# Graph network kernel: two adds of the node stage move from TensorE's identity matmuls to VectorE

**Profiler page.** One profiled execution on the slowest core, in us unless ns is written; L12 is line 12 of the kernel. 1 busy time (PEld: TensorE's weight loads), 2 busy tenths in 40 slices (PEclk: granted clock), 3 DMA queues, 4 the chain that ended last, 5 costly groups with the idle time before them and its releaser, 6 DMA issues.

```text
span 2088.2 us, 17732 instructions
## 1 busy us (share of the span) xinstructions
PE 1154.2 (55%) x4882; PEld 726.7 (35%) x4882; DVE 1305.6 (63%) x2408; ACT 872.7 (42%) x1821; POOL 1452.2 (70%) x1394
## 2 busy tenths in 40 slices
PE   3747767676633554455445155455555431677776
PEld 1313333332313444444444122222222211555555
DVE  5787888878754666656666245555555552566675
ACT  3635767675612434443444244444444410232222
POOL 5777777777417777777776277777777747877770
PEclk9978999999965555555555566666666655788777
DMA  6333444444221344434443312122222123454441
GB/s 194 85 83 84 122 105 125 107 129 107 65 66 26 94 112 112 111 92 100 112 112 89 98 31 39 31 39 39 40 39 40 30 50 92 108 128 120 121 124 52
DMA packets 243233, 180.27 MB, mean 86 GB/s; under 512 B 145172, under 2 KB 221282, under 8 KB 243034
## 3 DMA queue, kind: packets, MB, share of 16 engines
q1 hardware_dynamic: 176786, 139.46, 22.7%
q0 software_dynamic: 63664, 39.59, 12.7%
q10 hardware_dynamic: 2696, 0.23, 0.1%
HBM read 80.38 MB, written 102.37 MB: 88 GB/s over the span
## 4 chain that ended last, share of the span: by engine, by line
POOL 42%; issue 17%; PE 14%; DVE 14%; ACT 9%; DMA 4%; DVEq 0%; SPq 0%; ACTq 0%; POOLq 0%
POOL got L604 19%; POOL scratch L604 19%; PE ps_m L767 5%; ACT sign_out L957 5%; POOL arena L686 4%; PE ps_m L894 3%; ACT rows L985 2%; PE ps_hist L717 2%; DVE arena L1256 2%; DVE scanned L1418 2%; DVE prod_both L1432 2%; DMA arena<-group_sums,gidx 1%; DVE part_sum L1439 1%; PE ps_hist L718 1%; ACT keep L976 1%
## 5 line engine op out<-in xcount | busy, mean ns | idle before, releaser
L604 POOL DMA_INDIRECT x_src<-in_x,src_i x392 | 403.2, 1028 | 144.6 <-issue 126.5
L604 POOL DMA_INDIRECT got<-group_sums,last_of_src x392 | 400.7, 1022 | 126.2 <-issue 124.3
L604 POOL DMA_INDIRECT scratch<-group_sums,last_of_src x392 | 391.4, 999 | 124.7 <-issue 124.1
L767 PE MATMUL ps_m<-w,turned 128*128 128x512 f32 (+1 forms) x616 | 368.0, 711 | 73.6 <-DVE prod_both L1432 50.8
L957 ACT ACTIVATE sign_out<-ps_hist,arena 128x392 f16<-128x392 f32 x392 | 226.7, 583 | 201.7 <-PE ps_hist L718 199.1
L686 POOL DMA_INDIRECT arena<-group_sums,gidx x200 | 249.0, 1245 | 67.0 <-issue 59.2
L1418 DVE TENSOR_TENSOR_SCAN scanned<-keep,group_part 128x240 f32<-128x240 bf16 (+1 forms) x448 | 259.0, 645 | 19.0 <-ACT rows L985 10.7
L812 PE MATMUL ps_turn<-ident,prod_both 128*128 128x128 f32 x224 | 60.9, 428 | 298.6 <-DVE prod_both L1583 298.6
L985 ACT ACTIVATE rows<-scanned 128x952 f32<-128x952 f32 (+2 forms) x84 | 190.6, 2269 | 33.3 <-DVE scanned L1418 33.3
L717 PE MATMUL ps_hist<-key_hi,arena 128*128 128x392 f16 x392 | 134.7, 344 | 98.1 <-ACT sign_out L957 54.0
L757 PE MATMUL ps_turn<-ident,padded 128*128 128x128 f32 x224 | 49.4, 360 | 251.0 <-DVE padded L1651 246.9
(11 more groups left out here) (222 smaller groups left out, 2186.2 us busy)
## 6 DMA issues: line engine op xcount, KB each, us to landing
group_sums<-rows SPq DMA_DIRECT2D x56, 896.0 KB
group_sums<-rows SPq DMA_DIRECT2D x56, 476.0 KB, 4.5
arena<-edge_src SPq DMA_DIRECT2D x28, 896.0 KB, 4.4
group_sums<-rows SPq DMA_DIRECT2D x28, 448.0 KB
x_src<-in_x,src_i POOLq DMA_INDIRECT x392
got<-group_sums,last_of_src POOLq DMA_INDIRECT x392
scratch<-group_sums,last_of_src POOLq DMA_INDIRECT x392
x_src<-in_x SPq DMA_DIRECT2D x20, 280.0 KB
```

What stands on the lines that cost most here:

```text
L604: pool.indirect_dma_start(out=to[:, t, :], out_offset=None, in_=table, in_offset=bass.IndirectOffsetOnAxis(ap=of[:, k * K + t:k * K + t + ...
L767: mm = pe.matmul(ps_msg[g % 2][:, cols * t:cols * (t + at_once)], turns[:, g * P:(g + 1) * P], w[:, t:t + at_once, :], start=True, stop=True)
```

**Timings so far.**

| | before |
|---|---|
| median of 3 runs | 2095.39 us (2092.11 to 2097.5) |
| the profiled execution's own time, its span | 2090.01 us, 2088.2 us |
| TensorE matmuls busy | 1154.2 us (55%) |
| VectorE busy | 1305.6 us (63%) |
| ScalarE busy | 872.7 us (42%) |
| GpSimd busy | 1452.2 us (70%) |
| node stage: gathers (L686), 200 in number | first start 1728.8 us, last start 2040.9 us |
| DMA issue to landing of a gather there | median 3.9 us |

**Reference program.**

```python
def _layernorm(x, axis=-1, eps=1e-05):
    m = jnp.mean(x, axis=axis, keepdims=True)
    v = jnp.var(x, axis=axis, keepdims=True)
    return (x - m) / jnp.sqrt(v + eps)

def _L0_gnn_ref(feat, efeat, W_e, b_e, bias, src, dst):
    ew = (efeat @ W_e + b_e).reshape(E, in_f, out_f)
    msg = jnp.einsum('ei,eio->eo', feat[src], ew)
    summed = jax.ops.segment_sum(msg, dst, num_segments=N)
    cnt = jax.ops.segment_sum(jnp.ones((E,), feat.dtype), dst, num_segments=N)
    return summed / jnp.maximum(cnt, 1.0)[:, None] + bias

def _rgcn_layer(x, src, dst, edge_type, W, root, bias):
    out = x @ root + bias
    x_src = x[src]
    for r in range(W.shape[0]):
        mask = (edge_type == r).astype(x.dtype)
        s = jax.ops.segment_sum(x_src * mask[:, None], dst, num_segments=x.shape[0])
        cnt = jax.ops.segment_sum(mask, dst, num_segments=x.shape[0])
        out = out + (s / jnp.clip(cnt, 1.0)[:, None]) @ W[r]
    return out

x = _layernorm(x + _L0_gnn_ref(x, ...))                               # x1
h = jax.nn.relu(_rgcn_layer(x, ..., W1, root1, b1))
x = _layernorm(x + _rgcn_layer(h, ..., W2, root2, b2))                # the output
```

**Modification.** x1 plus the third layer's sums, and on top of them b2, are now two VectorE adds into a new buffer zz, placed behind the first two adds of a chunk; the read of ps_y adds zz in place of the bias. The four identity matmuls are gone, and each root2 product now starts its own accumulation. D["z"], which frees x1n and the gathers' buffer, is now given by VectorE; TensorE's wait on D["w"] moves to the root2 products.

```diff
--- before.py
+++ after.py
@@ -308,7 +308,7 @@
         ht = dense(P, T4 * NPART)
         x1t = dense(P, T8 * NPART)
         xn = [dense(NPART, DC * FEAT, FEAT) for _ in range(2)]
-        vv, cc1, x1n, cc2, res, qq = ([dense(NPART, DC * FEAT, FEAT) for _ in range(2)] for _ in range(6))
+        vv, cc1, x1n, zz, cc2, res, qq = ([dense(NPART, DC * FEAT, FEAT) for _ in range(2)] for _ in range(7))
         ww = dense(NPART, DC * FEAT, FEAT)
         dst_ = {n: dense(NPART, DC) for n in ("1sum", "1ss", "1dev", "1inv", "2sum", "2ss", "2dev")}
         inv2 = [dense(NPART, DC) for _ in range(2)]
@@ -402,7 +402,7 @@
 
 
         D = layer_sems("d", "v stat1 center1 q1 ss1 std1 x1 x1t x1t_sb h_mm h ht ht_sb y z w sum2 center2 q2 ss2 std2"
-                       " inv2 result", "out x_in")
+                       " inv2 result zsum", "out x_in")
         D["in"] = [sem(f"ld_in{s}") for s in range(4)]
 
 
@@ -895,25 +895,15 @@
                                            x1t[:, m * NPART:(m + 1) * NPART],
                                            wr1[:, :, :].rearrange("p c f -> p (c f)"), start=True, stop=True)
                         mm.then_inc(D["h_mm"], 1)
-                if not static or 2 <= k <= DCHUNKS + 1:
-                    above(pe, D["w"], k - 2)
-                    sums2 = nr[(s + 2) % 4][:, :, AT[2]:AT[2] + SLOTS[2]]
-                    for a, b in ((0, 8), (8, DG)):
-                        cols = ps_y[:, 64 * a:64 * b]
-                        pe.matmul(cols, idn, x1n[s % 2][:, GRP * a:GRP * b, :].rearrange("p c f -> p (c f)"),
-                                  start=True, stop=False)
-                        mm = pe.matmul(cols.rearrange("p (c f) -> p c f", c=b - a), idn, sums2[:, a:b, :],
-                                       start=False, stop=False)
-                    mm.then_inc(D["z"], 1)
                 if not static or k < DCHUNKS:
                     turn_x1(0)
                     turn_x1(1)
                 if not static or 2 <= k <= DCHUNKS + 1:
+                    above(pe, D["w"], k - 2)
                     above(pe, D["ht_sb"], 3 * (k - 1))
                     for m in range(T4):
                         mm = pe.matmul(ps_y[:, 64 * m:64 * m + 64], ht[:, m * NPART:(m + 1) * NPART],
-                                       wr2[:, :, :].rearrange("p c f -> p (c f)"), start=False,
-                                       stop=m in (7, T4 - 1))
+                                       wr2[:, :, :].rearrange("p c f -> p (c f)"), start=True, stop=True)
                     mm.then_inc(D["y"], 1)
                 if second:
                     for g in range(3):
@@ -1694,6 +1684,14 @@
                     above(dve, D["stat1"], 3 * k + 1)
                     dve.tensor_tensor(vv[s % 2], vv[s % 2], over_rows(bias_row[0:NPART, 0:FEAT], DC, FEAT), ALU.add) \
                         .then_inc(D["v"], 1)
+                if not static or 2 <= k <= DCHUNKS + 1:
+                    above(dve, D["w"], k - 3)
+                    above(dve, D["x1"], k - 1)
+                    dve.tensor_tensor(grouped(zz[s % 2]), grouped(x1n[s % 2]), views((s + 2) % 4)[2],
+                                      ALU.add).then_inc(D["zsum"], 1)
+                    above(dve, D["zsum"], k - 1)
+                    dve.tensor_tensor(zz[s % 2], zz[s % 2], over_rows(bias_row[0:NPART, FEAT + HID:], DC, FEAT),
+                                      ALU.add).then_inc(D["z"], 1)
                 if first:
                     above(dve, D["v"], k + 1)
                     dve.tensor_reduce(dst_["1sum"], vv[s % 2], AX.X, ALU.add).then_inc(D["stat1"], 1)
@@ -1703,11 +1701,11 @@
                     dve.scalar_tensor_tensor(cc1[s % 2], over_last(dst_["1sum"], FEAT), -1.0 / FEAT, vv[s % 2],
                                              ALU.mult, ALU.add).then_inc(D["center1"], 1)
                 if second:
+                    above(dve, D["z"], k - 2)
                     above(dve, D["y"], k - 2)
                     above(dve, D["center2"], k - 3)
                     dve.tensor_tensor(ww, ps_y.rearrange("p (c f) -> p c f", f=FEAT),
-                                      over_rows(bias_row[0:NPART, FEAT + HID:], DC, FEAT), ALU.add) \
-                        .then_inc(D["w"], 1)
+                                      zz[(s + 1) % 2], ALU.add).then_inc(D["w"], 1)
                 if third:
                     above(dve, D["q2"], k - 3)
                     dve.tensor_reduce(dst_["2ss"], qq[1], AX.X, ALU.add).then_inc(D["ss2"], 1)
```

**After the run.** The kernel needs nearly the same time, 0.26% less.

The changed kernel takes 2090.12 us (median of 20 runs, 2085.02 to 2095.23) against 2095.74 us of the kernel before in the same comparison (20 runs): ratio 0.9974, 95% interval 0.9965 to 0.9982. That is 5.6 us less, or 0.26%.

The account below looks back on a forecast made before the run. With GpSimd's gathers alone setting the node stage's pace, it summed 5.5 us (waits and VectorE's lateness) + 2.2 + 1.7 + 1 in the drain to 10.4 us saved, forecasting 2085.5 us, range 2079 to 2093.

Parts of the forecast that it names:

- the gathers alone set the pace: Node stage: VectorE's round shrinks by about 3 us below GpSimd's, so 2.2 us times 20 chunks can't be gained.
- 5 us of GpSimd's waits for TensorE: Node stage: GpSimd's idle time put down to the identity matmuls, 5.1 us over 154 gathers, was to go.
- the 4.6 us per chunk: VectorE's wait at the x1 multiply for the identity matmuls; the two adds, 1.65 us per chunk, were to fit in it.
- The prediction's way to the other side: Adds ahead of the statistics on VectorE's in-order chain cost 20 x 1.65 = 33 us if gathers slow; slower by over 0.3%: 0.06.
- an earlier x1 multiply: Drain behind the last gather: the x1 multiply was to come about 2.2 us earlier.
- the second group of identity matmuls: Drain through TensorE behind the last gather: dropping this group was to free about 1.7 us.
- the third: Drain: of the third identity group perhaps 1 us is left, as ScalarE's bias-and-ReLU pass and its successors must end anyway.
- VectorE's late start: 0.5 us in which VectorE was late, expected to go along with GpSimd's waits.

**Why the prediction was right within its range and wrong in one of its two halves.**

The main cause of the measured 5.6 us is the drain: from VectorE's start of the last chunk to the end the kernel took 42.55 us before and 35.85 us after, 6.7 us less, as TensorE no longer has the identity matmuls ahead of its last products; the gathers' stage ahead of it took 312.1 us before and 313.4 us after. The drain repeats in the other kernels: 42.2 to 42.7 us in the three that have the identity matmuls in every turn, 35.7 to 35.9 us in the three that have two VectorE instructions in their place.

The prediction was 2085.5 us, 10.2 us below the 2095.7 us of the kernel before in the final comparison and 9.9 us below the 2095.39 us it started from; 2090.12 us were measured, inside the stated range of 2079 to 2093, but within 0.3% of before, to which it had given a chance of 0.24. (Its own terms add up to 10.4 us, which would be 2085.0 us.)

**What set the pace.** It said that GpSimd's gathers and a loop of TensorE and VectorE turn at nearly the same speed, and that with the identity matmuls gone the gathers alone set the pace. Right: after the change VectorE waited for a gather's landing at the head of all 20 rounds (95.8 us), before at 11 (49.0 us), and GpSimd had no wait for TensorE left. With the two-input VectorE instructions of the node stage replaced by single-input ones, which made the gathers quicker, the kernel with identity matmuls made GpSimd wait 11.4 us for TensorE and the one without them not at all.

**The step that failed.** It took 5 us of GpSimd's waits for TensorE as time that the gathers' stage would gain. The stage lost 1.3 us. The gaps between gathers fell by 3.7 us only, since each of the eight waits that make up the 5.1 us holds the usual gap of 0.30 us, which stays. And the gathers' busy time rose by 4.9 us, from 249.0 to 253.9. The cause is that a gather which begins while VectorE runs an instruction with two SBUF tensors as inputs is held until that instruction ends (its start shifts to about 0.1 us before that end). By the timelines, 28 of the 200 gathers took over 1.25 us before and 60 after, each of them begun beside such an instruction; the others took 1.19 to 1.20 us on average. With every such instruction of the node stage replaced by one of the same length with a single input, all 200 gathers took 1.18 to 1.22 us, the stage 298.0 us in place of 313.4, and the kernel 2072.01 us. It is the inputs and not the size of the output: the 25 gathers that began while VectorE wrote as many elements from one tensor in PSUM and one in SBUF all took 1.18 to 1.21 us.

The Trainium skill, SBUF — State Buffer, section Who interferes with whom, says that a VectorE instruction with two SBUF inputs contends with a GpSimd instruction that reads SBUF, and that one with a single SBUF input, outside certain modes, doesn't. The runs agree for a gather, which reads its row numbers (gidx) from SBUF: 238.6 us of gathers with single inputs, 253.9 us with the real instructions.

**Why it came with the change.** Not because of the two new adds alone: with them left out, the gathers were busy 255.3 us. Each kernel without the identity matmuls that kept its two-input instructions had 253 to 256 us, each with them 249 to 251. In the kernel before, one signal, the end of the identity matmuls (L905), released both the waiting GpSimd and VectorE's x1 multiply, as its timeline shows:

```profile
1899.39 1.20 POOL L686 DMA_INDIRECT arena<-group_sums,gidx  x1 [0.30 <-PE ps_hist L905]
1899.45 0.82 DVE L1730 TENSOR_TENSOR x_src<-x_src 125x640 f32<-125x640 f32 x1 [4.07 <-PE ps_hist L905]
```

The gather started just ahead of the two-input multiply and lost nothing. That this fixed step between the two engines is what kept the hits down to 28 is read from the traces, and no run changed the step alone. It doesn't carry to every kernel: with the two adds put into the kernel before, which keeps the identity matmuls, 53 gathers took over 1.25 us (250.9 us busy in all). It is shown that the hits are the cost, and not why they are as many as they are.

**The price of the adds.** It said that VectorE would take the two adds, 1.65 us per chunk, out of the 4.6 us per chunk in which it waited for the identity matmuls, and so put them at nothing. That was wrong as a mechanism: with the adds put into the kernel before, a round took 17.0 to 17.3 us in place of some 15.8, and the kernel 2113.52 us, 20 us more. They stand ahead of the centering, for which ScalarE's square waits, behind which in ScalarE's order stands the bias-and-ReLU pass that TensorE's turn needs. In the changed kernel they cost nothing in the gathers' stage (313.4 us with them, 314.4 us without), as the loop had lost its 2.2 us identity group at the same time and the gathers were slower than the rest. In the drain they did cost: with the two adds left out it took 33.4 us in place of 35.9, with two sums over one tensor in their place 35.7, so they took 2.5 us there as time of VectorE. The prediction's way to the other side, adds paid at every turn for 33 us and a kernel near 2115 us (its terms add up to 2118), is near to what the kernel before with the adds showed, but its reason (slower gathers beside a busier VectorE) is not the one.

**The drain.** It gave 4.9 us (2.2 for an earlier x1 multiply, 1.7 for the second group of identity matmuls and 1 for the third), and 0.5 us for VectorE's late start. The start came 0.3 us sooner behind the last gather (4.36 us after its start in place of 4.70), and the drain itself gave 6.7. The x1 multiply came 2.2 us earlier, as said, but that the number fits is in part luck: its wait for the identity matmuls, 3.87 us, went whole but for 0.20 us, and the two adds ahead of it took 1.5 us of that back. The second identity group was worth 2.16 us, where 1.7 was said. Of the third, 1.27 us showed at the start of the last root2 group and 0.57 was lost behind it to the adds' share of VectorE, so 0.7 remained where 1 was said. The rest, 1.6 us, goes with a quicker TensorE: the last root1 group of ten matmuls took 3.46 us before, at a granted clock of 0.60, and 2.39 us after, at 1.00, and the root2 group ahead of it 3.36 and 2.30 us, of which 0.57 us showed. Both kernels had a stretch of lower clock. Before, it was 0.76, 0.80 and 0.60 from 2050 to 2056.7, 2062.4 and 2068 us, in which TensorE was busy 6.07 of 6.7, 4.16 of 5.7 and 5.53 of 5.6 us; after, it was 0.56 from 2056 to 2061 us, with TensorE busy 4.72 of 5 us, and 1.00 from there on. The prediction had no term for the clock, and the change alone doesn't decide it: the ten matmuls took 3.58 us in the kernel with identity matmuls and single-input VectorE instructions, but 2.39 us in two others with identity groups in the turns ahead, the one with the change in the last two turns only and the kernel before with the adds put in. What sets it stays open. With the change made only in the last two turns the drain took 38.4 us, so these two give 4.2 us; the other 2.5 us are put down to the earlier x1 multiply, which no run shows alone.

In sum, the stage that 5 us were expected of gave -1.3, the late start 0.3 and the drain 6.7: 5.7 us between the two profiled stretches, 5.6 us between the medians. That the total still fell inside the range owes something to luck: the stage and the late start gave 6.5 us less than said, and the drain 1.8 us more, of which 1.6 is TensorE's speed.

**What to carry to other kernels.**

A wait seen on the pacing engine is not a gain until it is known what the engine does next: subtract the gap that stays anyway, and look at which of its instructions are long and what ran when they began. Beside a GpSimd that issues indirect gathers, count the VectorE instructions with two SBUF inputs; here they held the gathers for 15 us of 313 (253.9 against 238.6), more than the whole change was worth. An engine's idle time pays for an added instruction only if the wait comes behind that instruction in the engine's order and no other engine waits for what stands between the two; the place of the wait tells, not its length.

**What the runs showed of the hardware.**

A gather that began while VectorE ran an instruction with two SBUF inputs took 1.20 us and, on top, the time from 0.1 us behind its own start to the end of VectorE's instruction; this gives all but 3 of the 200 durations of the changed kernel within 0.08 us. Those 3 gathers began 0.03 us behind the start of VectorE's instruction, took 1.19 to 1.21 us, and the instruction took up to 0.89 us in place of 0.82. Another 5 began up to 0.04 us ahead of such an instruction and took their 1.20 us as well. The 120 two-input instructions that began over 0.1 us into a gather took 0.83 us at most. By these durations a gather keeps VectorE out for under 0.1 us of its 1.2, while VectorE keeps a gather out for nearly its whole 0.8. The Trainium skill, SBUF — State Buffer, section SBUF: two separate sides, has whichever starts first keep the shared ports for its whole instruction; for VectorE's side the traces agree, for the gather's the 0.07 us measured here is far below its 1.2 us.
